# Edge messages of a graph network: r folded into fp32 one-hot gathers over four row groups

**Trace summary.** One profiled execution on the slowest core, in us unless ns is written; L12 is line 12 of the kernel. 1 busy time (PEld: TensorE's weight loads), 2 busy tenths in 40 slices (PEclk: granted clock), 3 DMA queues, 4 the chain that ended last, 5 costly groups with the idle time before them and its releaser, 6 DMA issues. The chain is left out here.

```text
span 1008.0 us, 33754 instructions
## 1 busy us (share of the span) xinstructions
PE 913.9 (91%) x13132; PEld 543.3 (54%) x13132; DVE 827.0 (82%) x999; ACT 736.7 (73%) x900; POOL 139.1 (14%) x334
## 2 busy tenths in 40 slices
PE   1594988839999999999999999999999999998987
PEld 1573555515555555555555555555555555556965
DVE  4377799928999988999988999988999988994565
ACT  2354799727888888888888888888888888883035
POOL 1001000011212111212111212111222111210000
PEclk9998999959999999999999999999999999998989
DMA  3892011153344343344343344344344344332304
GB/s 79 187 244 72 3 45 45 45 135 96 108 119 115 95 125 98 104 118 116 95 122 100 95 123 118 96 115 109 94 117 125 96 110 113 94 95 72 97 22 146
DMA packets 89967, 103.35 MB, mean 103 GB/s; under 512 B 30016, under 2 KB 55872, under 8 KB 88768
## 3 DMA queue, kind: packets, MB, share of 16 engines
q1 hardware_dynamic: 87360, 98.48, 37.5%
q10 hardware_dynamic: 2304, 4.20, 1.2%
q0 software_dynamic: 256, 0.00, 0.0%
HBM read 73.29 MB, written 29.36 MB: 102 GB/s over the span
## 5 line engine op out<-in xcount | busy, mean ns | idle before, releaser
L812 DVE TENSOR_TENSOR big<-psum,rE 128x1024 f32<-128x1024 f32 x512 | 625.0, 1225 | 83.7 <-PE psum L749 79.4
L836 ACT ACTIVATE big<-big 128x1024 f32<-128x1024 f32 x512 | 537.0, 1063 | 123.8 <-DVE big L812 120.1
L749 PE MATMUL psum<-nodes,pick 114*128 114x512 f32 x1024 | 378.0, 451 | 19.3 <-DMA nodes<-x_d 18.6
L766 PE MATMUL psum<-big,wblk 128*32 128x128 f32 x8192 | 330.4, 279 | 0.6 <-ACT big L836 0.6
L766 PEld LDWEIGHTS psum<-big,wblk 128*32 128x32 f32 x8192 | 193.2, 109 | 164.3 <-issue 114.2
L749 PEld LDWEIGHTS psum<-nodes,pick 114*128 114x128 f32 x1024 | 153.8, 189 | 117.5 <-issue 101.9
L459 POOL TENSOR_TENSOR X<-Xf,X 128x512 fp32r<-128x512 f32 x32 | 41.2, 1288 | 486.0 <-ACT X L485 486.0
L721 POOL COPY wblk<-wE 32x64 f32 (+1 forms) x256 | 74.9, 293 | 176.7 <-PE psum L766 140.8
L470 PE MATMUL psum<-Wbg,x1s 128*64 128x128 f32 x256 | 55.8, 302 | 0.0
L468 PE MATMUL psum<-Wag,x1s 128*64 128x128 f32 x256 | 55.7, 302 | 0.0
L468 PEld LDWEIGHTS psum<-Wag,x1s 128*64 128x64 f32 x256 | 24.9, 137 | 46.5 <-issue 46.4
(11 more groups left out here) (144 smaller groups left out, 789.6 us busy)
## 6 DMA issues: line engine op xcount, KB each, us to landing
nodes<-x_d SPq DMA_DIRECT2D x64, 512.0 KB
x_d<-X SPq DMA_DIRECT2D x32, 512.0 KB, 2.7
nodes<-x_d SPq DMA_DIRECT2D x64, 256.0 KB
pick<-s_d SPq DMA_DIRECT2D x128, 64.0 KB
hT<-in_x SPq DMA_DIRECT2D x8, 512.0 KB, 5.2
adM_d<-big ACTq DMA_DIRECT2D x16, 256.0 KB, 3.7
s_d<-X SPq DMA_DIRECT2D x32, 128.0 KB, 2.6
big<-adM_d SPq DMA_DIRECT2D x16, 256.0 KB, 2.7
```

The lines of the kernel that those rows point to most:

```text
L749: ins = pe.matmul(hbuf[c % 2][:, GB * D * j:GB * D * j + GB * D], pick[jh][0:R_END, P * t:P * t + P], nodes[jh][0:R_END, GB * D * tb:GB * ...
L766: ins = pe.matmul(psS[par][32 * a:32 * a + 32, D * hf:D * hf + D], wblk[:, blk:blk + 32], z[c % RING][:, GB * D * j + D * a:GB * D * j + D ...
L812: v.tensor_tensor(z[c % RING].rearrange("p (t g f) -> p t g f", g=GB, f=D), hbuf[c % 2].rearrange("p (t g f) -> p t g f", g=GB, f=D), r.un ...
L836: act.activation(z[c % RING], z[c % RING], ACT.Gelu).then_inc(g_ready, 1)
```

**Timings so far.**

| | us |
|---|---|
| measured, median of 2 | 1010.95 (1010.53 to 1011.37) |
| span of the profiled execution | 1008.0 |
| its own time | one of the 2 above, within 0.84 of each other |
| busy TensorE / VectorE / ScalarE / GpSimd | 913.9 / 827.0 / 736.7 / 139.1 |
| the edge stage, by the trace | about 210 to 907 |
| multiply by r, L812, on VectorE | 625.0 (512 of 1225 ns) |
| Gelu, L836, on ScalarE | 537.0 (512 of 1063 ns) |
| gather matmuls, L749 | 378.0 (1024) |
| summing matmuls, L766 | 330.4 (8192 passes) |

**Task.**

```python
ei = jnp.broadcast_to(slots[:, :, None, :], (b, n, n, d))
ej = jnp.broadcast_to(slots[:, None, :, :], (b, n, n, d))
h = jnp.concatenate([ei, ej], axis=-1) @ We1 + be1
h = (h - mean(h)) * jax.lax.rsqrt(var(h) + 1e-5) * ge + bge
edge_out = jax.nn.gelu(h, approximate=False) @ We2 + be2
w = adjacency * (1.0 - jnp.eye(n))
messages = jnp.einsum('bij,bijd->bid', w, edge_out)
delta = mlp(jnp.concatenate([slots, messages], axis=-1))
return slots + delta
```

**Patch.** The edge stage goes over 256 units, each of 8 nodes i and all 64 nodes j of four graphs. A gather is now 16 fp32 matmuls of 25 contraction rows (8 of A, 16 of B, one of bge), the four graphs in four row groups of 32 partitions. The one-hot matrix holds r: SyncE loads r to 25 partitions and VectorE multiplies it by a 0/1 pattern. ScalarE's Gelu reads PSUM, in two instructions of 512 and 1536 elements; the multiply by r after the gather and the row of 1 / r are gone. GpSimd makes the adjacency weights. The variance stage now computes the variance as a [64 x 64] matrix per graph, makes A and B of all graphs, takes roots in batches of four, and stores r, A and B to DRAM; the edge stage waits for all of these stores. Its loads for half a group (four units) are 4 of r, 16 of A and 4 of B, into three slots. The node sums go to SBUF untransposed, and the node MLP's stage turns them. All loops of the edge stage are unrolled.

```diff
+IW, JW = 8, 16
+NI, NJ = N // IW, N // JW
+NU = NG * NI
+UW = NJ * GB * D
+HU = 4
+HALVES = NU // HU
+SLOTS = 3
+LAG = 2
+ZR = 4
+K_A, K_B, K_ONE, K_END = 0, IW, IW + JW, 32
+C_ID, C_OFF, C_CEN, C_PICK, C_ROW, C_OFFE = 0, 128, 256, 384, 384 + IW * N, 384 + IW * N + IW
+C_ALL = C_OFFE + NJ * NI
...
+    i, j = np.arange(IW * N) // N, np.arange(IW * N) % N
+    for a in range(GB):
+        for r in range(IW):
+            c[32 * a + K_A + r, C_PICK:C_ROW] = i == r
+        for r in range(JW):
+            c[32 * a + K_B + r, C_PICK:C_ROW] = j // NJ == r
+        c[32 * a + K_ONE, C_PICK:C_ROW] = 1
     e = np.arange(P)
-    q, jj = e // JW, e % JW
-    for jh in range(JH):
-        for g in range(GB):
-            for t in range(T):
-                c[:, C_OFFE + (jh * GB + g) * T + t] = Q * t + q != JW * jh + jj
-    c[e, C_JJ + jj] = 1
-    for part in range(4):
-        for g in range(GB):
-            c[R_S + GB * part + g, C_BM + 4 * (part % 2) + g] = 1
-    for part in range(2):
-        c[R_C + part, C_BM + 4 * part:C_BM + 4 * part + GB] = 1
-    c[:R_C, C_ROW], c[R_C:, C_ROW + 1] = 1, 1
-    sel = c[:, C_SEL:].reshape(P, T, P)
-    sel[R_C:R_END] = 1
-    for t in range(T):
-        for lo in (0, 1):
-            sel[R_B + 2 * jj + lo, t, e] = 1
-            sel[R_A + 2 * (Q * (t % (T // TB)) + q) + lo, t, e] = 1
+    c[e, C_ROW + e // JW] = 1
+    for J in range(NJ):
+        for I in range(NI):
+            c[:, C_OFFE + J * NI + I] = IW * I + e // JW != NJ * (e % JW) + J
...
+                def operand(m):
+                    if m >= 2:
+                        pe.wait_ge(xs_done, m - 1)
+                    o = bank[6 + m % 2]
+                    for a in range(GB):
+                        at = slice(N * (GB * m + a), N * (GB * m + a) + N)
+                        pe.matmul(o[0:N, D * a:D * a + D], x1T[:, at], wt["Wag"][:], start=(a == 0), stop=True, skip_group_check=True)
+                        last = pe.matmul(o[N:P, D * a:D * a + D], x1T[:, at], wt["Wbg"][:], start=(a == 0), stop=True,
+                                         skip_group_check=True)
+                    last.then_inc(x_psum, 1)
...
+                def root(b):
+                    act.wait_ge(var_done, VB * (b + 1))
+                    v = var[:, 256 * VB * b:256 * VB * (b + 1)]
+                    act.activation(v, v, ACT.Sqrt, bias=cols[:, EPSC + 1:EPSC + 2]).then_inc(sq_done, 1)
...
+                def operand(m):
+                    v.wait_ge(x_psum, m + 1)
+                    if m >= 2:
+                        v.wait_ge(x_out[m % 2], 32 * (m // 2))
+                    v.tensor_tensor(xs[m % 2].rearrange("p (a f) -> p a f", f=D), bank[6 + m % 2][:].rearrange("p (a f) -> p a f", f=D),
+                                    bias_x[:].unsqueeze(1).broadcast_to([P, GB, D]), ALU.add).then_inc(xs_done, 1)
+                def inverse(b, quarter):
+                    v.wait_ge(sq_done, b + 1)
+                    at = var[:, 256 * (VB * b + quarter):256 * (VB * b + quarter + 1)]
+                    v.reciprocal(at, at).then_inc(rc_done, 1)
...
+                def store_x(m):
+                    sp.wait_ge(xs_done, m + 1)
+                    for half in range(2):
+                        sp.dma_start(x_d[half, GB * m:GB * m + GB].rearrange("a i f -> i a f"),
+                                     xs[m % 2][N * half:N * half + N, :].rearrange("p (a f) -> p a f", f=D)).then_inc(x_out[m % 2], 16)
+                def store_r(b):
+                    sp.wait_ge(rc_done, VB * b + VB)
+                    for s in range(2):
+                        sp.dma_start(r_d[8 * VB * b:8 * VB * (b + 1)].rearrange("(q s) i j -> s i q j", s=2)[s],
+                                     var[N * s:N * s + N, 256 * VB * b:256 * VB * (b + 1)].rearrange("p (q j) -> p q j", j=N)
+                                     ).then_inc(r_out, 16)
+                for m in range(NG):
+                    store_x(m)
+                    if m % (2 * VB) == 2 * VB - 1 and m >= 6 * VB - 1:
+                        store_r(m // (2 * VB) - 2)
+                store_r(NC // VB - 2)
+                store_r(NC // VB - 1)
...
-                        r = rE[:, bass.ds(g * GE + GB * T * jh, GB * T)].rearrange("p (g t) -> p t g", t=T)[:, t0:t0 + CT, :]
-                        v.tensor_tensor(z[c % RING].rearrange("p (t g f) -> p t g f", g=GB, f=D),
-                                        hbuf[c % 2].rearrange("p (t g f) -> p t g f", g=GB, f=D),
-                                        r.unsqueeze(3).broadcast_to([P, CT, GB, D]), ALU.mult).then_inc(z_ready, 1)
...
-                        act.activation(z[c % RING], z[c % RING], ACT.Gelu).then_inc(g_ready, 1)
...
+        gsA = hT
+        z = [big[:, UW * i:UW * i + UW] for i in range(ZR)]
+        pick = [picks[:, HU * IW * N * s:HU * IW * N * (s + 1)] for s in range(SLOTS)]
+        row = [rows[:, HU * NJ * D * s:HU * NJ * D * (s + 1)] for s in range(SLOTS)]
+        psS = bank[7]
+        pk_in = [sem(f"pk_in{i}") for i in range(SLOTS)]
+        row_in = [sem(f"row_in{i}") for i in range(SLOTS)]
+        pk_ones, pk_ready, h_ready, g0_ready, g_ready, w_blk, sum_done, gs_ready = map(
+            sem, ("pk_ones", "pk_ready", "h_ready", "g0_ready", "g_ready", "w_blk", "sum_done", "gs_ready"))
+        def gather_bank(u, a):
+            return bank[0] if a == 0 else bank[3 * (u % 2) + a]
...
         with nc.Block() as block:
...
+                sp.wait_ge(r_out, 32 * (NC // VB))
+                for i in range(2):
+                    sp.wait_ge(x_out[i], 32 * (NG // 2))
+                for h in range(HALVES):
+                    s, g, I0 = h % SLOTS, h // 2, HU * (h % 2)
+                    if h in (1, 2):
+                        sp.wait_ge(pk_ones, h)
+                    if h >= SLOTS:
+                        sp.wait_ge(h_ready, HU * (h - SLOTS) + HU)
+                    for a in range(GB):
+                        b = GB * g + a
+                        sp.dma_start(pick[s][32 * a:32 * a + K_ONE, :],
+                                     r_d[b, IW * I0:IW * (I0 + HU)].rearrange("i j -> (i j)").partition_broadcast(K_ONE)).then_inc(pk_in[s], 16)
+                    for a in range(GB):
+                        b = GB * g + a
+                        for J in range(NJ):
+                            sp.dma_start(row[s][32 * a + K_A:32 * a + K_B, :].rearrange("p (I J f) -> p I J f", J=NJ, f=D)[:, :, J],
+                                         x_d[0, b, IW * I0:IW * (I0 + HU)].rearrange("(I p) f -> p I f", p=IW)).then_inc(row_in[s], 16)
+                        sp.dma_start(row[s][32 * a + K_B:32 * a + K_ONE, :].rearrange("p (I n) -> p I n", n=NJ * D),
+                                     x_d[1, b].rearrange("(p J) f -> p (J f)", J=NJ).unsqueeze(1).broadcast_to([JW, HU, NJ * D])
+                                     ).then_inc(row_in[s], 16)
+            PK_LOADS, ROW_LOADS = GB * 16, GB * (NJ + 1) * 16
...
             @block.gpsimd
...
+                pool.wait_ge(r_out, 32 * (NC // VB))
+                pool.memset(pick[1], 1.0).then_inc(pk_ones, 1)
+                pool.memset(pick[2], 1.0).then_inc(pk_ones, 1)
+                for u in range(NU):
+                    g, I = u // NI, u % NI
+                    if u >= HU:
+                        pool.wait_ge(sum_done, u - HU + 1)
+                    blk = wblk[:, NJ * GB * 32 * (I % HU):NJ * GB * 32 * (I % HU + 1)]
+                    kb, g0 = g // 4, GB * (g % 4)
+                    src = wE[:, 512 * kb:512 * kb + 512].rearrange("p (J g I) -> p J g I", J=NJ, I=NI)[:, :, g0:g0 + GB, I]
+                    pool.tensor_tensor(blk.rearrange("p (J a c) -> p J a c", a=GB, c=32)[:, :, :, IW * (I % HU):IW * (I % HU) + IW],
+                                       src.unsqueeze(3).broadcast_to([P, NJ, GB, IW]),
+                                       cst[:, C_ROW:C_ROW + IW].unsqueeze(1).unsqueeze(1).broadcast_to([P, NJ, GB, IW]),
+                                       ALU.mult).then_inc(w_blk, 1)
...
             @block.tensor
...
+                def gather(u):
+                    h, i = u // HU, u % HU
+                    s = h % SLOTS
+                    if i == 0:
+                        pe.wait_ge(row_in[s], ROW_LOADS * (h // SLOTS + 1))
+                    pe.wait_ge(pk_ready, u + 1)
+                    if u >= 1:
+                        pe.wait_ge(g0_ready, u)
+                    if u >= 2:
+                        pe.wait_ge(g_ready, u - 1)
+                    picked = pick[s][:, IW * N * i:IW * N * (i + 1)].rearrange("p (e J) -> p J e", J=NJ)
+                    for J in range(NJ):
                         for a in range(GB):
...
+                            q = slice(32 * a, 32 * a + 32)
+                            last = pe.matmul(gather_bank(u, a)[:, D * J:D * J + D], picked[q, J],
+                                             row[s][q, D * (NJ * i + J):D * (NJ * i + J) + D], start=True, stop=True)
```

(145 more changed lines are left out.)

403 lines of the change are left out of this document (73 added, 330 removed).

**Effect.** Change in run time: +18.3%.

The changed kernel took 1195.76 us (median of 2, 1195.54 to 1195.99), the kernel before 1010.95 us: a ratio of 1.183, 95% interval 1.179 to 1.186. It is slower by 185 us. The profiled execution is the one of 1195.99 us, with a span of 1194.0 us.

A forecast was written before the change was run, and what follows sets the result against it. The prediction took SyncE's issue queue to bound the edge stage at 64 x 14.8 = 950 us; with 310 us for all else that sums to 1260 us. It predicted 1250 us, range 1080 to 1420.

The forecast's parts named there:

- An issue takes 0.33 to 0.75 us whatever its bytes; a half takes 14.8 us: Edge stage, SyncE's queue: issuing 24 loads per half group takes 14.8 us, above the engines' 10.4, bounding the stage at 950 us.
- With three slots SyncE never gets ahead: Edge-stage loads: three slots give SyncE no lead, so its issues bound the stage at 64 x 14.8 = 950 us.
- 2.6 us a unit for TensorE, 665 us, a gain of 30 us if the engines set the pace: Edge stage, TensorE: gather 1.75 us plus sums 0.83 us a unit, 256 units 665 us against 695 before.
- The strongest way to the other side: SyncE keeps up, and the time is 975 us: Edge-stage loads: small issues of A cost far less, so the time is 310 + 665 = 975 us; chance of faster 0.08.
- The multiply by r leaves VectorE, ScalarE reads PSUM, about 2.2 us a unit: Edge stage: VectorE sheds 1225 ns a chunk; ScalarE's two Gelus of 512 and 1536 elements take about 2.2 us a unit.
- The rest is even: Variance stage: fewer table loads and steps offset added operand matmuls and the wait for stores; all outside the edge stage stays 310 us.

**Why the time was forecast and its reason was not.**

**The main cause, by the numbers.** The edge stage went from 696 to 882 us, the whole of the loss. Two things make it up: a longer unit, 95 us, and time lost around the units, 91 us.

First, the unit. A unit of the new stage takes TensorE 3.09 us, 791 us for 256, where the kernel before needed 696 / 256 = 2.72 us for the same pairs (in which TensorE also made A and B of the next group): +95 us. Of the 3.09 us, 1.96 are the gather's 32 weight loads of 128 columns, 61 ns each. With half the weight columns they took 1.05 us and the unit 2.18; with half the streamed columns they stayed at 1.96. The old gather had 4 passes for the same pairs, each streaming 512 columns, so its weights were used four times as long, and it took 1.32 us (two pairs of passes, 0.66 each):

```profile
499.75 0.73 PE L749 MATMUL psum<-nodes,pick 114*128 114x512 f32 x2
500.41 0.64 PE L766 MATMUL psum<-big,wblk 128*32 128x128 f32 x16
500.99 0.73 PE L749 MATMUL psum<-nodes,pick 114*128 114x512 f32 x2
```

The new one swaps 4 passes for 32 that use their weights for 128 columns each. The four row groups do not help a cost that lies in the loading: the spacing of 61 ns a pass is that of loads which follow one another, though this was read from the spacing and not tested by itself. The page "TensorE: Matmul & The Clock Gate" of the Trainium skill, section "LDWEIGHTS (loading the stationary operand)", says that a load's time goes by its columns, so that a 32x128 load takes as long as a 128x128 one. The halving of the columns agrees (61 to 33 ns a pass); no run changed the rows. The Trainium skill's figure there, columns / 1.2, would be 107 ns for 128 columns; the sustained spacing here is 61 ns, and the measurement decides.

Second, 91 us are lost around the units. With the edge stage's loads left out after the first three halves, the unit stayed at 3.09 us and the kernel fell from 1195.8 to 1114.4 us: 81 us were due to the loads. They hardly make TensorE wait for data (about 4 us after the start of the stage); they make its instructions late. The unrolled stream brings in 130 blocks of 16 KB in the stage. TensorE stops 23 times for over 0.8 us with no wait named, always at the same place of a block (the stops lie on a grid of 251.6 matmul passes and loads, of which the stage has 130 steps), and each stop ends 1.5 to 2.4 us after a block's transfer. The granted clock then falls to half for some microseconds. By the traces with and without the loads, about 64 us of the loss are the stops themselves and, as an estimate, 20 us the half clock (92 us more of it, in which a unit takes 3.94 us in place of 3.09); some 6 of the 91 us stay without the loads. That the loads delay the blocks in the transfer engines rather than elsewhere is argued: those engines were 0.71 busy with the loads and 0.01 without, and a block's transfer took 1.29 and 1.05 us.

The page "Runtime: NRT & Kernel Launch" of the Trainium skill, section "Instruction fetch mechanics", says that instructions come in blocks of 16 KiB or 256 instructions and that crossing into the next is "mostly hidden". The block size agrees with the 130 transfers and with the grid. That it is hidden holds here with the transfer engines idle, and not with them 0.71 busy. The Trainium skill gives TensorE room for 2048 instructions there; that agrees with a loop of some 3072 being brought in again and one of some 1024 not.

**"An issue takes 0.33 to 0.75 us whatever its bytes; a half takes 14.8 us": wrong, and this was the step that carried the forecast.** It made SyncE's queue the bound of the edge stage, 64 x 14.8 = 950 us. I gave r 0.75 us from a load with a different pattern, A a middle value of 0.5, and B 0.66. Measured: r 0.38, A 0.33 to 0.35, B 0.31, a half 8.5 us (median of all 8.7). Over 600 us SyncE's queue waited 202 us for TensorE. It did not bound the stage: TensorE did, with 3.09 us a unit and the stops.

**"With three slots SyncE never gets ahead": wrong** for the same reason. With three slots the rows were waited for about 4 us in all once the stage ran, in its first 60 us. But the slots matter: with two slots, and TensorE's part as a loop of 8 units, TensorE waited for its rows some 3 us in every group, and the kernel took 1241.0 us.

**"2.6 us a unit for TensorE, 665 us, a gain of 30 us if the engines set the pace": wrong, the term was mis-sized.** The gather's loads came out 0.21 us longer (1.75 forecast, 1.96 measured), and the sums were right (0.83 and 0.81). Left out were the two idle gaps of a unit, 0.12 and 0.20 us, between gather and sums. A unit was thus 3.09 in place of 2.6 us, in 256 units 125 us, which turn the gain of 30 us into the loss of 95. What makes the gaps was not tested.

**"The strongest way to the other side: SyncE keeps up, and the time is 975 us": half right.** SyncE did keep up, and the time was 1196 in place of 975: TensorE's longer unit and the time lost around the units took 221 us more than that case allowed.

**"The multiply by r leaves VectorE, ScalarE reads PSUM, about 2.2 us a unit": right, and it bought nothing.** VectorE lost 473 us of work and ScalarE's unit is 0.60 + 1.44 us. Before, VectorE (1.225 us) and TensorE (0.66 + 0.58 us) filled a chunk's 1.24 us together. Freeing the one while giving the other more did not pay.

**"The rest is even": right**, 311.6 and 312.0 us.

**Not foreseen at all:** instruction fetches behind the loads. So it was luck that the range of 1080 to 1420 us held 1196: the forecast rested on a wrong bound (950 us for the stage, from SyncE) that lay near the right length (791 + 91 = 882, from TensorE). With SyncE's issues at their measured times the same working gives 975 us, a gain, and not the loss that was measured.

**Open.** The loads read their weights with a step of four elements; contiguous weights were not tried, so how much of the 61 ns is the step is not known. Halving the weight columns also halves the output's rows, so those two are not told apart. A short loop together with three slots was not tried, so the gain from having no instruction transfers while the loads run is not known. Nor does any run give the new stage a gather with more streamed columns per load.

**What to carry to other kernels.**

Count a gather's weight loads, not only its streamed columns: here 32 passes of 128 streamed columns took 1.96 us of loads, and halving the streaming saved nothing of it. Add up TensorE's sequence for a unit with the gaps between its parts before an engine beside it is relieved. When an unrolled stream is long and the transfer engines are busy, look for stops with no releaser, compare them with the instruction transfers, and count the instructions between two stops. A loop of 24 units did not end the transfers and one of 8 did, but neither was faster than the unrolled stage here (1258.6 and 1241.0 us against 1195.8), the second with one load slot fewer.

**What was not expected of the hardware.**

- The gather's 32 loads of 128 columns take 1.96 us at the full clock and at half of it, while 32 of 64 columns go from 1.05 to 1.59 us and the 32 of the sums from 0.81 to 1.48 us.
- With 64 in place of 128 columns streamed in the gather the granted clock, at half since just before the stage in both kernels, did not rise again for the whole stage, with TensorE shown busy for 200 of 200 us. The kernel took 135 us more by doing less (one execution).
- A loop of 24 units brought in its instructions again and again (167 transfers, 146 unrolled) and stopped for 126 us in place of 53. With a loop of 8 units there were 24 transfers in all.
- TensorE's 23 stops with no wait named all lie on one grid in its instruction stream with the step of one 16 KB block, 21 of them at an eighth block from the first or at the one after it.
